# Two tiles of 32 fetched row by row by SyncE and ScalarE in the middle rounds of a graph network, with a split second normalisation

**Profiler page.** One profiled execution on the slowest core, in us unless ns is written; L12 is line 12 of the kernel. 1 busy time (PEld: TensorE's weight loads), 2 busy tenths in 40 slices (PEclk: granted clock), 3 DMA queues, 4 the chain that ended last, 5 costly groups with the idle time before them and its releaser, 6 DMA issues. The chain is left out here.

```text
span 11835.2 us, 140168 instructions
## 1 busy us (share of the span) xinstructions
PE 6767.1 (57%) x20914; PEld 4223.1 (36%) x20914; DVE 6398.8 (54%) x24157; ACT 4291.2 (36%) x14616; POOL 8558.7 (72%) x8690
## 2 busy tenths in 40 slices
PE   4688677966665555665556556556556555672000
PEld 4566566654332332333223223223323233351000
DVE  6577897989744444444444444444444444575443
ACT  5698666988522222222222222222222222372000
POOL 6675765757777777777777777777777777776777
PEclk7665667977777777777777877877777777896555
DMA  7998885668754444444444443444444444573221
GB/s 249 304 252 241 273 278 170 219 222 283 222 155 125 116 114 115 116 114 118 113 115 116 114 117 113 118 114 113 119 113 116 115 113 118 152 234 116 67 63 55
DMA packets 970284, 1804.49 MB, mean 152 GB/s; under 512 B 412878, under 2 KB 423548, under 8 KB 970061
## 3 DMA queue, kind: packets, MB, share of 16 engines
q1 hardware_dynamic: 687725, 1384.14, 34.8%
q0 software_dynamic: 282336, 418.19, 16.3%
HBM read 1070.12 MB, written 738.89 MB: 153 GB/s over the span
## 5 line engine op out<-in xcount | busy, mean ns | idle before, releaser
L365 POOL DMA_INDIRECT r_g<-y_t,idx_s x5768 | 5561.9, 964 | 1942.5 <-issue 1850.0
L1945 DVE SCALAR_TENSOR_TENSOR F<-r_g,scan_s,F 128x96 f32<-128x96 f32 x5488 | 1768.9, 322 | 3991.4 <-DMA r_g<-y_t,idx_s 3217.9
L2074 ACT ACTIVATE H<-r_pu,kc_e 128x96 f32 (+1 forms) x5474 | 1344.5, 356 | 5551.7 <-PE r_pu L2046 5517.7
L2046 PE MATMUL r_pu<-r_S,ident 128*128 128x384 f32 x2688 | 1728.4, 790 | 2838.2 <-DVE r_S L1947 2838.2
L2046 PEld LDWEIGHTS r_pu<-r_S,ident 128*128 128x128 f32 x2688 | 676.9, 277 | 3586.4 <-DVE r_S L1947 3252.6
L1947 DVE SCALAR_TENSOR_TENSOR r_S<-r_S,scan_s,r_g 128x96 f32<-128x96 f32 x5488 | 1720.8, 314 | 0.5
L2028 PE MATMUL r_pu<-H,ident 128*128 (+2 forms) x2744 | 1514.4, 642 | 93.0 <-DMA r_c<-c_t 86.9
L2029 PE MATMUL r_pu<-r_c,ident 128*128 128x384 f32 (+1 forms) x2744 | 1342.3, 577 | 0.0
L2028 PEld LDWEIGHTS r_pu<-H,ident 128*128 128x128 f32 x2744 | 771.5, 282 | 763.3 <-issue 649.7
L2029 PEld LDWEIGHTS r_pu<-r_c,ident 128*128 128x128 f32 x2744 | 660.9, 241 | 552.7 <-issue 349.8
L2335 PE MATMUL e_pc<-e_S,B 128*128 128x96 f32 x2 | 0.7, 474 | 1054.8 <-DVE e_o L2379 1054.8
(11 more groups left out here) (329 smaller groups left out, 11891.9 us busy)
## 6 DMA issues: line engine op xcount, KB each, us to landing
r_c<-c_t SPq DMA_DIRECT2D x686, 384.0 KB, 3.9
y_t<-H SPq DMA_DIRECT2D x672, 384.0 KB
r_g<-y_t,idx_s POOLq DMA_INDIRECT x5880
kv_t<-n_kv SPq DMA_DIRECT2D x49, 776.0 KB, 6.5
y_t<-d_yx SPq DMA_DIRECT2D x98, 384.0 KB
agg_t<-e_S SPq DMA_DIRECT2D x49, 416.0 KB, 4.4
x1s_t<-e_xb SPq DMA_DIRECT2D x50, 384.0 KB, 4.9
h_t<-e_h SPq DMA_DIRECT2D x50, 384.0 KB, 5.4
```

The costliest lines, as they stand in the source:

```text
L365: G.indirect_dma_start(out=to(j), out_offset=None, in_=table, in_offset=bass.IndirectOffsetOnAxis(ap=idx_s[:, h, j:j + 1], axis=0)).then_i ...
L1945: own.add(V.scalar_tensor_tensor(out=F[:, 0:D], in0=g[:, j, :], scalar=scan_s[:, h, j, 1:2], in1=F[:, 0:D], op0=ALU.mult, op1=ALU.add))
L2046: last = T.matmul(pu[h % 2][g][:], ident[:], S[:, h % 2, 4 * g:4 * g + 4, :], start=False, stop=True)
L2074: last = A.activation(v[:, j, :], pu[h % 2][j // 4][:, j % 4, :], ACT.Copy, scale=k[:, j, 0:1])
```

**Starting point.**

| what | value |
|---|---|
| median of 3 runs | 11838.4 us (11835.81 to 11839.76) |
| the profiled execution's own time | 11836.91 us |
| its span in the trace | 11835.2 us |
| GpSimd busy | 8558.7 us (72%) |
| TensorE busy | 6767.1 us (57%) |
| VectorE busy | 6398.8 us (54%) |
| ScalarE busy | 4291.2 us (36%) |
| dense pass (second, `d_`): scatters | from 562.7 to 1124.8 us |
| first round | about 2600 to 3150 us |
| middle rounds (`L1947`) | 3169.7 to 10200.1 us |
| DMA share, 700 to 1300 us | 0.87 |
| DMA share, 4400 to 9900 us | 0.41 |
| ScalarE busy, 4400 to 9900 us | 1157.10 of 5500 us |

**Task.**

```python
h = jnp.maximum(_layernorm(x, axis=-1), 0.0)
x = x + _L0_gnn_ref(h, ...)        # attention over edges
h = jnp.maximum(_layernorm(x, axis=-1), 0.0)
x = x + _L1_gnn_ref(h, ...)        # gated messages, update, layer norm
h = jnp.maximum(_layernorm(x, axis=-1), 0.0)
x = x + _L2_gnn_ref(h, edge_index) # sixteen rounds, below
h = jnp.maximum(_layernorm(x, axis=-1), 0.0)
x = x + _L3_gnn_ref(h, ...)        # product with W, one weighted sum

# inside _L2_gnn_ref, row/col are source/destination with self loops
h = x
for _ in range(16):
    h_neighbors = jax.ops.segment_sum(norm * h[row], col, num_segments=N)
    h = (1.0 - ALPHA) * h_neighbors + ALPHA * x
```

**Change tried.** Three parts. In the middle rounds, every group of four batches (32 tiles) from the second group to the twelfth, 11 groups of a round, has the last tile of its second and of its fourth batch fetched by plain DMAs of one row each (two halves of 48 elements): per batch of the group SyncE issues 16 rows for each of the two tiles, and ScalarE 16, so each issues 128 rows in a group. Row numbers are read from SBUF into registers with `values_load`. VectorE waits for eight more semaphores in those batches. GpSimd issues 7 instead of 8 gathers in them, 22 fewer in a round of 392. In the dense pass the interleaved tile `yx` becomes two contiguous ones, and of the second normalisation's 8 tiles ScalarE does 4 and VectorE 4. In the first round VectorE's sum of the start term and the own value is left to TensorE, as two more matmuls into PSUM.

```diff
 PAIRS = NB // 2
 PER = [PAIRS + 1, PAIRS]
 K = 4
+SHARE = 4
 HALF = J // 2
 OF = [len(range(h, NB, K)) for h in range(K)]
 GB = K
@@ -28,6 +29,9 @@
 NX = NB + 1
 OFX = [len(range(h, NX, K)) for h in range(K)]
 ROUNDS = 16
+SINGLE = NB // K - 1
+PART = P // (2 * K)
+TWO = 2
 ALPHA = 0.1
 NONE = 65535
...
     out_tail = dram("out_tail", CH, D)
+    one_t = nc.dram_tensor("one_t", [TWO * (SINGLE + 1), P], I32, kind="Internal").ap()
 
...
 
-        def gathers(table, to, h, done):
+        def gathers(table, to, h, done, tiles=J):
             G.sem_inc(s_turn_p)
-            for j in range(J):
+            for j in range(tiles):
                 G.indirect_dma_start(out=to(j), out_offset=None, in_=table,
                                      in_offset=bass.IndirectOffsetOnAxis(ap=idx_s[:, h, j:j + 1], axis=0)
...
-            yx = sb("d1_yx", [P, K, J, 2 * D], F32, p0)
+            x2 = sb("d1_x2", [P, K, J, D], F32, p0)
+            y0 = sb("d1_y0", [P, K, J, D], F32, p0)
             st = sb("d1_st", [P, 2, J, 6], F32, p0)
...
 
                     def store(b, n, h):
                         after(sp, s_y0, b + 1)
-                        sp.sem_inc(s_turn_s)
-                        sp.dma_start(rows_of(x2n_t, 0, b), yx[:, h, :, D:2 * D]).then_inc(s_st[h], 16)
+                        after(sp, s_yn, b + 1)
+                        sp.sem_inc(s_turn_s)
+                        sp.dma_start(rows_of(x2n_t, 0, b), x2[:, h]).then_inc(s_st[h], 16)
                         for t in y_t:
-                            sp.dma_start(rows_of(t, 0, b), yx[:, h, :, 0:D]).then_inc(s_st[h], 16)
+                            sp.dma_start(rows_of(t, 0, b), y0[:, h]).then_inc(s_st[h], 16)
                     skewed(sp, (6, store_e), (2, load_x), (-2, load), (7, store), (0, load_h0), (-2, load_turned))
                     clear_stale(sp)
...
                         act.wait_ge(s_st[h], 48 * n)
-                        ln_norm(act, b, yx[:, h, :, D:2 * D], yx[:, h, :, 0:D], rn2[:, h], s_rn2, ACT.Relu
-                                ).then_inc(s_y0, 1)
+                        after(act, s_rn2, b + 1)
+                        for j in range(SHARE):
+                            last = A.activation(y0[:, h, j, :], x2[:, h, j, :], ACT.Relu,
+                                                scale=rn2[:, h, 0, j:j + 1], bias=rn2[:, h, 1, j:j + 1])
+                        last.then_inc(s_yn, 1)
                     skewed(act, (0, turned(0)),
                            (4, lambda b, n, h: ln_root(act, b, mv2[:, h], rn2[:, h], s_mv2, s_sd2)),
...
-                        V.tensor_tensor(yx[:, h, :, D:2 * D], xs[:, h], ln[:, h], ALU.add).then_inc(s_x2, 1)
+                        V.tensor_tensor(x2[:, h], xs[:, h], ln[:, h], ALU.add).then_inc(s_x2, 1)
 
...
                     def stats2(b, n, h):
                         after(dve, s_x2, b + 1)
-                        after(dve, s_rn2, b - 3)
+                        after(dve, s_y0, b - 3)
                         after(dve, s_mv2, b)
-                        ln_stats(dve, own4, b, yx[:, h, :, D:2 * D], st[:, 1], mv2[:, h], s_mv2)
+                        ln_stats(dve, own4, b, x2[:, h], st[:, 1], mv2[:, h], s_mv2)
 
                     def scale2(b, n, h):
-                        after(dve, s_y0, b - 3)
+                        after(dve, s_yn, b - 3)
+                        after(dve, s_mv2, b + 1)
+                        dve.wait_ge(s_st[h], 48 * n)
                         own5.step(b)
-                        ln_scale(dve, own5, b, mv2[:, h], rn2[:, h], s_sd2, s_rn2)
+                        c = slice(SHARE, J)
+                        v = y0[:, h, c, :]
+                        own5.add(V.tensor_tensor(v, x2[:, h, c, :], mv2[:, h, c, 0:1].to_broadcast([P, J - SHARE, D]),
+                                                 ALU.subtract))
+                        after(dve, s_sd2, b + 1)
+                        own5.do(V.reciprocal(rn2[:, h, 0, :], rn2[:, h, 2, :]))
+                        own5.end()
+                        V.scalar_tensor_tensor(out=rn2[:, h, 1, 0:SHARE], in0=mv2[:, h, 0:SHARE, 0], scalar=-1.0,
+                                               in1=rn2[:, h, 0, 0:SHARE], op0=ALU.mult, op1=ALU.mult).then_inc(s_rn2, 1)
+                        V.scalar_tensor_tensor(out=v, in0=v, scalar=0.0,
+                                               in1=rn2[:, h, 0, c].unsqueeze(2).to_broadcast([P, J - SHARE, D]),
+                                               op0=ALU.max, op1=ALU.mult).then_inc(s_y0, 1)
                     skewed(dve, (3, scale), (3, evict(1)), (2, add(0)), (4, scale2), (2, stats), (3, update),
                            (0, evict(0)), (1, add(1)), (3, stats2))
         s_sc.close(OF)
@@ -1680,7 +1704,6 @@
...
             S = sb("r0_S", [P, 2, J, D], F32, p5)
             cs = sb("r0_c", [P, K, J, D], F32, p5)
-            cy = sb("r0_cy", [P, 2, J, D], F32, p5)
             ys = sb("r0_y", [P, K, J, D], F32, p5)
             yn = sb("d3_y", [P, K, J, D], F32, p5)
...
@@ -1771,11 +1794,13 @@
                 @block.tensor
                 def _(pe):
                     def start(b, n, h):
-                        after(pe, s_cy, b + 1)
+                        pe.wait_ge(s_yo[h], 16 * (n + 1))
+                        after(pe, s_ck, b + 1)
                         after(pe, s_y, b - 1)
                         for g in range(2):
-                            last = T.matmul(pu[h % 2][g][:], ident[:], cy[:, h % 2, 4 * g:4 * g + 4, :],
-                                            start=True, stop=False)
+                            c = slice(4 * g, 4 * g + 4)
+                            T.matmul(pu[h % 2][g][:], ident[:], yo[:, h, c, :], start=True, stop=False)
+                            last = T.matmul(pu[h % 2][g][:], ident[:], cs[:, h, c, :], start=False, stop=False)
                         last.then_inc(s_cu, 1)
...
 
-                    def start_sum(b, n, h):
-                        after(dve, s_ck, b + 1)
-                        after(dve, s_cu, b - 1)
-                        V.tensor_tensor(cy[:, h % 2], cs[:, h], yo[:, h], ALU.add).then_inc(s_cy, 1)
-
                     def finish(b, n, h):
                         after(dve, s_xo, b + 1)
                         after(dve, s_z, 2 * b + 2)
                         dve.wait_ge(s_so[h], 48 * n)
                         V.tensor_tensor(ot[:, h], zt[:, h], xo[:, h], ALU.add).then_inc(s_o, 1)
...
             cs = sb("r_c", [P, K, J, D], F32, p6)
+            one_g = sb("r_one_g", [P, 2 * TWO, 2, D // 2 + 1], F32, p6)
+            one_i = sb("r_one_i", [2 * K, TWO * (SINGLE + 1), PART], I32, p6)
             S = sb("r_S", [P, 2, J, D], F32, p6)
             pu = [[ps(f"r_pu{h}{g}", [P, 4, D], p6) for g in range(2)] for h in range(2)]
...
 
             def gathered(r, n, h, less=0):
 
+                if h % TWO == 1:
+                    before = 0 if isinstance(n, int) and n == 0 else (J - 1) * n + 1
+                    return r * (16 * (J * OF[h] - SINGLE)) + 16 * before
                 return r * (16 * J * OF[h] - (LEFT if h == LB % K else 0)) + (16 * J * n - less)
+
+            def single(n, h):
+
+                return h % TWO == 1 and not (isinstance(n, int) and not 1 <= n <= SINGLE)
+
+            def singles(r, n):
+
+                return 16 * TWO * PART * (r * SINGLE + n)
+
+            def fetch(eng, r, odd, first, done, turn):
+
+                def part(b, n, h):
+                    if isinstance(n, int) and not 1 <= n <= SINGLE:
+                        return
+                    if isinstance(n, int) and n == 1 and h == 0:
+                        eng.wait_ge(s_oi, 32)
+                        after(eng, s_st, 16 * (NB + 1) * r)
+                        eng.sem_inc(turn)
+                        after(eng, s_zo, 16 * r)
+                        eng.sem_inc(turn)
+                    after(eng, done[h], singles(r, n - 1))
+                    eng.sem_inc(turn)
+                    after(eng, s_ss, r * NB + K * (n - 1))
+                    eng.sem_inc(turn)
+                    q = 2 * h + first
+                    for w in range(TWO):
+                        rows = one_i[q:q + 1, bass.ds(TWO * n + w, 1), :].rearrange("a n p -> a (n p)")
+                        _, at = nc.values_load_multi_w_load_instructions(
+                            rows, engines=[eng.engine], min_val=0, max_val=ROWS + SLOTS - 1,
+                            skip_runtime_bounds_check_because="every row number made from src lies in the table")
+                        for i in range(PART):
+                            p = slice(PART * q + i, PART * q + i + 1)
+                            eng.dma_start(one_g[p, bass.ds(n % 2 * TWO + w, 1), :, 0:D // 2],
+                                          y_t[odd][bass.ds(at[i], 1), :].rearrange("r (a d) -> r a d", a=2).unsqueeze(0)
+                                          ).then_inc(done[h], 16)
+                return part
 
             def rounds(eng, one):
```

(66 more changed lines are left out.)

**After the run.** New time over old: 2.1121, so slower.

| | before | after |
|---|---|---|
| median | 11835.34 us (11824.53 to 11842.11, 8 runs) | 24997.98 us (24987.85 to 25004.61, 8 runs) |
| ratio | | 2.1121, interval 2.1098 to 2.1144 |
| span of the profiled execution | 11835.2 us | 24968.0 us |
| middle rounds, first to last scan | 3169.7 to 10200.1 us: 7,030 us | 3140.9 to 23338.7 us: 20,198 us |

The kernel more than doubled its time. All of the loss lies in the middle rounds: 20,198 - 7,030 = 13,168 us, against 24968.0 - 11835.2 = 13,133 us of the whole span. A round went from 502 to 1,443 us.

The account below looks back on a forecast made before the run. GpSimd bounded the middle rounds before; one-row DMAs with activations on ScalarE were expected to bound them after. Sum: 11838 + 720 - 50 = 12508, or 12510 us, range 11360 to 13900.

Parts of the forecast that it names:

- GpSimd is the bound of the middle rounds before, at 1.30 us a gather; 22 fewer in a round are worth 400 us at best.: Fourteen middle rounds: GpSimd bounds them; 22 of 392 gathers removed per round save 400 us if nothing else limits.
- The row DMAs become the limit, and the kernel gets slower.: Middle rounds: 128 one-row DMAs each on SyncE and ScalarE outlast four batches' gathers, losing 720 us; slower 0.58.
- A row is issued every 0.30 us, as the one-row loads at the kernel's start are.: Row DMAs on SyncE and ScalarE: pitch taken from fixed-address one-row loads, 0.30 us, so 128 take 38.4 us.
- What registers add and what the small shape saves pull against each other.: Row DMAs of the middle rounds: reason given for taking the 0.30 us pitch as likeliest, between 0.20 and 0.40 us.
- 46.3 us a group, 720 us lost.: ScalarE's four batches: 38.4 us rows plus 7.9 us activations, 4.7 us more than now, times 11 groups and 14 rounds.
- GpSimd's 41.6 us: Middle rounds before the change: time of four batches, 32 gathers at 1.30 us; 39.0 us with 30 gathers.
- The range's upper end, 13,900 us: Whole kernel: slowest time in the predicted range of 11360 to 13900 us.
- ScalarE, with its activations, would be the later of the two queues.: Four batches of a middle round: besides 128 rows, ScalarE has 32 activations, 7.9 us, making 46.3 us.
- The dense pass gains 40 us and the first round 10 us.: Dense pass: 40 us from GpSimd's 38.6 us wait for ScalarE; first round: 10 us from a VectorE sum removed.

**Why the prediction was wrong.**

The main cause of the outcome: a row fetched by its own DMA takes 0.84 us of the queue that issues it, and 32 of them in each batch, with two register loads, make SyncE and ScalarE the bound of the middle rounds. A batch of the eleven groups takes 31.9 us where eight gathers of GpSimd took 10.2 us. With the rows given back to GpSimd and the rest of the change kept, the kernel took 11785.58 us instead of 24998, so the rows are the whole loss of 13,200 us.

- *GpSimd is the bound of the middle rounds before, at 1.30 us a gather; 22 fewer in a round are worth 400 us at best.* Right as to the bound: in the trace before GpSimd's idle time there is its own issue. The gain never showed, since another engine became the limit; afterwards 12,498 us of GpSimd's idle time end with a copy of ScalarE.
- *The row DMAs become the limit, and the kernel gets slower.* Right in direction and in mechanism.
- *A row is issued every 0.30 us, as the one-row loads at the kernel's start are.* This is the step that failed. Measured: 0.84 us. Those loads are one contiguous piece each at fixed addresses; a row here is two padded halves, with source and destination from registers. The halves are the larger part: where both addresses were constants, rows in halves still started every 0.72 us, each busy for 0.69 us. The registers add the other 0.12 us; with them the issue itself is busy for 0.60 us, and 0.24 us go to two register instructions (0.064 and 0.029 us) and the gaps around them. With one piece and a constant destination, the source still from a register, a row started every 0.43 us and was busy for 0.23 us, and the kernel took 16564.25 us instead of the 23908.92 us of the same kernel with halves. One piece alone is not enough: with a destination from a register it was cut into 16 pieces, busy for 0.53 to 0.55 us and 0.76 us apart.
- *What registers add and what the small shape saves pull against each other.* Both add. The trace before had a sign of it, in loads into one partition, most of them with a source address from a register (minimum/median/maximum in ns):

```profile
L248 SPq DMA_DIRECT2D n_x<-x_tail x49: 238/957/1554, 40.3 to 516.7; - x49
L248 SPq DMA_DIRECT2D d_ea<-e_tail x49: 227/228/272, 562.4 to 1097.9; - x49
...
L248 SPq DMA_DIRECT2D e_x<-e_tail x49: 632/688/793, 1859.3 to 2486.5; - x49
```

  `d_ea` lands as one piece, `e_x` in 8 pieces of 32 elements: 0.228 against 0.688 us. The sign isn't clean, for `n_x` is one piece as well and took 0.957 us at the median, in a stage with a DMA share of 0.95. The prediction priced a row by loads in one piece alone; had it taken `e_x` as the price of a row in pieces, it would have had 128 x 0.7 = 90 us a group from the issue alone, nearer the 114 us (4 x 28.55) that were measured, and by the same sum (90 + 7.9 - 41.6) x 154 = 8,700 us of loss, a kernel of 20,500 us.
- *Nothing was counted for the loads of row numbers.* They take 1.33 us (ScalarE) and 1.37 us (SyncE) for 16 numbers, twice in a batch, 5.4 us of a group. Under the Trainium skill's "Runtime: NRT & Kernel Launch", section "Instruction fetch mechanics", a register costs about 200 ns to load even in bulk; here 1.33 / 16 = 0.083 us each, so the measurement is the one to use.
- *46.3 us a group, 720 us lost.* Measured: 4 x 31.9 = 127.6 us a group against 40.9 with all rows gathered by GpSimd (7,017 us / 14 / 49 x 4), 86.7 us more, times 154 groups = 13,350 us, which is the loss within 2%. The form of the sum held, rows times pitch plus ScalarE's own work in a chain (128 x 0.84 + 7.9, and with the loads of row numbers 121 of the 127.6 us); its pitch was mis-sized 2.8 times, and since only the excess over GpSimd's 41.6 us counts, the loss came out 18 times as large. The range's upper end, 13,900 us, stood for a pitch of 0.37 us.
- *ScalarE, with its activations, would be the later of the two queues.* True, but it hardly mattered: with ScalarE's rows left out and SyncE issuing its own alone, the kernel still took 24575.22 us, its rows just as slow (0.600 us busy). SyncE's queue alone is enough, and the two don't contend; ScalarE's alone wasn't run.
- *The dense pass gains 40 us and the first round 10 us.* With the rows given back, the kernel was 19 us faster than before on the same chip (ratio 0.9985, 0.9975 to 0.9995). The mechanism was right: GpSimd's wait for ScalarE in the dense pass went and its scatters ended after 542.5 instead of 562.1 us, half of the gain that was forecast. In the first round it was the other way: from first to last scan it took 518.3 us before and 491.1 us in the kernel after, 27 us less. The 50 us of the two together were too much all the same.

**What to carry to other kernels.**

Before work moves from a busy engine to "idle" queues, multiply the number of DMAs by the time one issue of just that shape takes on the queue, taken from a row with as many pieces and the same addressing, and compare with the budget: here a batch had 10 us for 32 issues, and the shortest issues into one partition in the trace before took 0.23 us, ahead of any register work. Keep a row one contiguous piece, and its destination a constant: the register that chose the place in the buffer made 16 pieces of one. A gather of 128 rows by one indirect DMA cost GpSimd 1.30 us, 0.010 us a row; by single DMAs it cost 0.84 us a row. And a DMA issue in ScalarE's program delays whatever stands behind it in that program: look at who waits for those instructions, here GpSimd, before placing one there.

**What the runs showed of the hardware.**

- A DMA of one row of 96 elements, its source address from a register and its destination a constant, was issued in 0.21 to 0.24 us as one piece (2 packets) and in 0.56 to 0.61 us as two (4 packets). With a destination from a register the contiguous row went as 16 pieces (32 packets) in 0.53 to 0.55 us, the row of two as before (4 packets, 0.60 us). So it is not the number of packets; among these rows, being more than one piece goes with the step. It is no rule for all DMAs: SyncE's loads over 128 partitions (below) were issued in 0.34 us, and the one-piece loads of `n_x` (above) took 0.957 us. Why that is so wasn't shown.

```profile
L1966 SPq DMA_DIRECT2D r_c<-c_t x686: 322/338/1169, 3157.1 to 10168.0; - x172
```

  The Trainium skill, "DMA: Bandwidth & Descriptors", section "Why a DMA increments its semaphore by 16 and not by 1", says that a DMA issued by SyncE or ScalarE uses the largest number of engines up to 16 that divides the slowest dimension of both sides, each engine posting its own increment, and that the issuing sequencer writes the rest. Two data packets and two for completion in a row of two halves agree with it, and so do 16 and 16 in a contiguous row of the loop, as 16 divides 96. The contiguous row with a constant destination had one and one; in what form its instruction carried it isn't known. If the sequencer's share of the increments were what costs, the row with one engine, which leaves 15 to it, should be the dearest; it is the cheapest, so that share isn't the difference of over 0.3 us.
- Two queues that issued at the same time didn't slow each other: 0.599 us busy on SyncE with ScalarE issuing as well, 0.600 us alone.
- In the dense pass, stores from contiguous tiles instead of an interleaved one cut the packets of 500 us from 162497 to 61091, and the DMA share only from 0.91 to 0.87, while the rate rose from 254 to 271 GB/s.
